# Two-layer graph attention: one vector's row by way of DRAM, one PSUM bank given to v alone, and another order of work

**Profiler page.** The page is one execution under the profiler, slowest core; times in us unless marked ns, Lnnn a source line. Parts: engine busy times, 40 slices in busy tenths (PEclk is TensorE's granted clock), DMA queues, the critical chain, the costliest instruction groups (busy, mean ns, idle before and its releaser), DMA issues.

```text
span 2050.4 us, 54225 instructions
## 1 busy us (share of the span) xinstructions
PE 2008.6 (98%) x17423; PEld 1266.3 (62%) x17423; DVE 1703.5 (83%) x4152; ACT 1607.2 (78%) x4491; POOL 1434.0 (70%) x1416
## 2 busy tenths in 40 slices
PE   6999999999999999999999999999999999999995
PEld 4666666666666666666666666666666666666652
DVE  8888888888888888888888888888888888888886
ACT  5778877877887787788788778778877877887775
POOL 2767776776777677677767767776776777677674
PEclk9999999999999999999999999999999999999998
DMA  6545554554554455455445555544554554555553
GB/s 201 127 112 126 138 121 116 138 131 115 130 134 120 116 138 130 115 131 135 118 118 138 128 115 131 137 116 118 136 129 115 133 136 115 120 137 127 107 106 88
DMA packets 611642, 258.30 MB, mean 126 GB/s; under 512 B 545040, under 2 KB 561424, under 8 KB 610960
## 3 DMA queue, kind: packets, MB, share of 16 engines
q1 hardware_dynamic: 611600, 257.78, 52.9%
HBM read 89.92 MB, written 33.55 MB: 60 GB/s over the span
## 4 chain that ended last, share of the span: by engine, by line
PE 97%; DVE 1%; DMA 1%; ACT 0%; issue 0%; POOL 0%; POOLq 0%; SPq 0%; DVEq 0%
PE ps_qk_b L698 6%; PE ps_qk_b L699 5%; PE ps_qk_b L701 5%; PE ps_qk_a L698 5%; PE ps_qk_a L699 5%; PE ps_qk_a L701 5%; PE ps_v_edge L698 5%; PE ps_o L698 5%; PE ps_v_edge L701 5%; PE ps_v_edge L699 5%; PE ps_o L699 5%; PE ps_o L701 5%; PE ps_whh L698 5%; PE ps_whh L701 5%; PE ps_whh L699 5%; PE ps_scores L740 5%
## 5 line engine op out<-in xcount | busy, mean ns | idle before, releaser
L510 POOL TENSOR_TENSOR qk_lo<-qk,qk_hi 128x512 f16<-128x512 f32 x256 | 323.0, 1281 | 175.4 <-DVE qk_hi L1300 175.3
L990 ACT ACTIVATE probs<-probs,neg_max 128x128 f32<-128x128 f32 x1024 | 396.5, 408 | 0.8 <-DVE neg_max L1350 0.8
L547 POOL TENSOR_TENSOR edge_relu<-edge_relu,barred 128x128 f32<-128x128 f32 x128 | 116.1, 907 | 389.8 <-ACT edge_relu L948 389.7
L1330 DVE CUSTOM_DVE_ANT_0 scrap<-ps_whh,a_row,undo 128x512 f32<-128x512 f32 x256 | 191.3, 747 | 137.7 <-ACT wh_hi L1006 137.7
L554 POOL TENSOR_TENSOR p_parts<-probs,p_parts 128x512 f16<-128x512 f32 x256 | 292.7, 1161 | 7.0 <-ACT p_parts L1015 7.0
L539 POOL TENSOR_TENSOR probs<-probs,row_inv_scaled 128x512 f32<-128x512 f32 x256 | 266.5, 1042 | 1.5 <-DVE row_inv_scaled L1407 1.5
L990 ACT ACTIVATION_READ_ACCUMULATOR probs<-probs,neg_max 128x1 f32 x1024 | 213.1, 208 | 0.0
L698 PE MATMUL ps_o<-woT_lo,ctxT_hi 128*128 128x512 f16 x512 | 195.1, 381 | 3.6 <-DVE ctxT_lo L1292 3.6
L698 PE MATMUL ps_whh<-w1T_lo,h2T 128*128 128x512 f16 x512 | 194.1, 379 | 2.3 <-DMA h2T<-h_parts 2.3
L699 PE MATMUL ps_o<-woT_hi,ctxT_lo 128*128 128x512 f16 x512 | 195.1, 381 | 0.0
L698 PE MATMUL ps_v_edge<-wvT_lo,h1T 128*128 128x512 f16 x512 | 194.1, 379 | 0.0
(11 more groups left out here) (129 smaller groups left out, 6201.0 us busy)
## 6 DMA issues: line engine op xcount, KB each, us to landing
x_norm<-in_x SPq DMA_DIRECT2D x128, 256.0 KB, 3.0
x_res<-in_x SPq DMA_DIRECT2D x128, 256.0 KB, 2.8
out<-y SPq DMA_DIRECT2D x128, 256.0 KB, 2.6
adj_sb<-in_adj SPq DMA_DIRECT2D x128, 128.0 KB, 2.7
h1T<-h_parts SPq DMA_TRANSPOSE x128, 3.4
pT<-p_parts SPq DMA_TRANSPOSE x128, 4.5
h2T<-h_parts SPq DMA_TRANSPOSE x128, 3.5
w_raw<-in_WkT SPq DMA_DIRECT2D x1, 1024.0 KB, 5.7
```

The lines of the kernel that those rows point to most:

```text
L510: nc.gpsimd.tensor_tensor(qk_lo[at], qk[:, f0:f0 + 2], qk_hi[at], ALU.subtract).then_inc(done, 1)
L990: ins = nc.scalar.activation(probs[:, u % 2, h], probs[:, u % 2, h], ACT.Exp, bias=neg_max[:, u % 2, h:h + 1], accum_out=row_sum[:, u % 2, ...
L1330: nc.vector.tensor_tensor_reduce(out=scrap[:], in0=ps_wh[:], in1=a_row[:, half], scale=(undo[:, 3:4], undo[:, 6:7])[half], scalar=0.0, op0 ...
```

**Old kernel.**

| what | value |
|---|---|
| median of 3 runs | 2052.6 us (2052.18 to 2053.35) |
| profiled execution, own time | 2052.2 us |
| its span | 2050.4 us |
| mean granted TensorE clock | 0.996 |
| TensorE busy | 2008.6 us (98%) |
| VectorE busy | 1703.5 us (83%) |
| ScalarE busy | 1607.2 us (78%) |
| GpSimd busy | 1434.0 us (70%) |
| DMA, queue 1 | 257.78 MB, 52.9% of 16 engines |
| longest wait of TensorE in the trace | 9.9 us, in the ramp |

**Reference program.**

```python
h = maximum(layernorm(x), 0)                      # layer 0
q, k, v = h @ WqT + bq, h @ WkT + bk, h @ WvT + bv
p = softmax(q @ k.T * SCALE * (adj + adj))        # per head
x = x + (p @ v) @ WoT + bo
h = maximum(layernorm(x), 0)                      # layer 1
Wh = h @ W
e = leaky_relu(Wh @ a[:512] + (Wh @ a[512:]).T, 0.2)   # Wh1 column + Wh2 row
att = softmax(where(adj > 0.5, e, -9e15), axis=1)
x = x + elu(att @ Wh)
```

**Patch.** Wh1 is stored from its column to a DRAM row of 128 values and loaded back to all partitions, in two buffers. The transposing product, its waits and the shared use of v's bank go away. The order of every engine's slot is another one; on TensorE context and scores now follow each other. The orders of ramp and drain are changed in the same manner (left out below but for the first loads). `at = n(u)` is the same address, kept in a register.

```diff
         wh_lo = sb("wh_lo", [P, 2, E], F16)
-        wh1 = sb("wh1", [P, 1])
+        wh1 = sb("wh1", [P, 2])
+
+        wh1_row = sb("wh1_row", [P, 2, S])
+        wh1_rows = nc.dram_tensor("wh1_rows", [2, P], F32).ap()
         wh2 = sb("wh2", [P, 2])
         edge_relu = sb("edge_relu", [P, S])
...
-        ps_v = bank("ps_v_edge")
+        ps_v = bank("ps_v")
         ps_wh = bank("ps_whh")
         ps_o = bank("ps_o")
         ps_d = bank("ps_ctx_hout")
-        edge_ps = ps_v[:, 0:S]
 
 
...
         wh2_made = sem("wh2_made")
-        edge_psum = sem("edge_psum")
+        wh1_out = [sem(f"wh1_out{j}") for j in range(2)]
...
+            def store_wh1(u):
+
+                if has(u):
+                    sp.wait_ge(wh1_made, n(u + 1))
+                    sp.dma_start(wh1_rows[u % 2].rearrange("(p b) -> p b", b=1), wh1[:, u % 2:u % 2 + 1])\
+                      .then_inc(wh1_out[u % 2], 16)
+
+            def load_wh1_row(u):
+                if has(u):
+                    sp.wait_ge(wh1_out[u % 2], n(16 * (u // 2 + 1), 32))
+                    sp.dma_start(wh1_row[:, u % 2], wh1_rows[u % 2].rearrange("(a p) -> a p", a=1).to_broadcast([P, S]))\
+                      .then_inc(wh1_row_in[u % 2], 16)
+
...
             def ramp():
                 load_x_norm(0)
+                load_w(0)
                 load_bias_columns()
-                load_w(0)
-                load_adj(0)
                 load_x_norm(1)
+                load_x_res(0)
                 load_x_norm(2)
                 load_w(1)
                 h1_split(0)
...
             def slot(t):
+
+                for k in (1, 2, 7, -5):
+                    n(t + k)
+                store_wh1(t - 4)
+                load_wh1_row(t - 4)
                 h2_split(t - 3)
                 load_x_res(t + 1)
                 turn_h2(t - 3)
-                store_y(t - 6)
                 h1_split(t + 4)
                 load_adj(t + 2)
                 turn_h1(t + 4)
                 probs_split(t - 1)
                 load_x_norm(t + 7)
                 turn_probs(t - 1)
+                store_y(t - 5)
...
             def slot(t):
-                result(t - 6)
-                edges_bar(t - 4)
                 probs_low(t - 1, 0)
                 probs_low(t - 1, 1)
+                edges_bar(t - 4)
                 qk_low_a(t)
                 qk_low_b(t)
                 rstd_1(t + 5)
                 rstd_2(t - 2)
+                result(t - 5)
                 probs_over_sum(t, 0)
+                probs_over_sum(t, 1)
                 x_and_bias(t - 1)
-                probs_over_sum(t, 1)
 
...
-            def values(u, edges_of):
-
+            def values(u):
                 if has(u):
                     if u == 0:
                         pe.wait_ge(w_lo_part, W_PARTS * 3)
                         pe.wait_ge(h1_turned[0], 16)
                     else:
                         pe.wait_ge(v_lo_made, n(u))
-                    if has(edges_of):
-                        pe.wait_ge(leaky_made, n(edges_of + 1))
                     buf, s0 = u // 2 % 2, (u % 2) * S
                     split_product(ps_v[:], lambda c: h1T[:, buf, 0, c, s0:s0 + S], lambda c: h1T[:, buf, 1, c, s0:s0 + S],
                                   lambda c: wT_hi["v"][:, c], lambda c: wT_lo["v"][:, c], C).then_inc(v_psum, 1)
...
                     split_product(ps_d[:], lambda c: att_hi[:], lambda c: att_lo[:],
                                   lambda c: wh_hi[:, u % 2], lambda c: wh_lo[:, u % 2], 1).then_inc(hout_psum, 1)
 
-            def edges(u, values_of):
-
-                if has(u):
-                    pe.wait_ge(wh1_made, n(u + 1))
-                    if has(values_of):
-                        pe.wait_ge(v_lo_made, n(values_of + 1))
-                    elif u >= 1:
-                        pe.wait_ge(leaky_made, n(u))
-
-                    pe.matmul(edge_ps, wh1[:, 0:1].to_broadcast([P, P]), ident[:], is_transpose=True,
-                              start=True, stop=True).then_inc(edge_psum, 1)
-
...
             def slot(t):
-                wh_product(t - 4)
+                pair_turned(t)
+                project_qk(t, 0, qk_a_psum, qk_a_made)
+                context(t - 2, h_of=t - 6)
                 scores(t)
-                pair_turned(t)
                 project_qk(t, 2, qk_b_psum, qk_b_made)
-                context(t - 2, h_of=t - 6)
-                edges(t - 4, values_of=t + 1)
-                project_qk(t, 0, qk_a_psum, qk_a_made)
                 o_product(t - 2)
+                values(t + 2)
                 h_product(t - 5, context_of=t - 2)
-                values(t + 2, edges_of=t - 4)
+                wh_product(t - 3)
 
...
             def edges_relu(u):
                 if has(u):
-                    act.wait_ge(edge_psum, n(u + 1))
+                    act.wait_ge(wh1_row_in[u % 2], n(16 * (u // 2 + 1), 32))
                     act.wait_ge(wh2_made, n(u + 1))
                     if u >= 1:
                         act.wait_ge(leaky_made, n(u))
-                    nc.scalar.activation(edge_relu[:], edge_ps, ACT.Relu, bias=wh2[:, u % 2:u % 2 + 1],
+                    nc.scalar.activation(edge_relu[:], wh1_row[:, u % 2], ACT.Relu, bias=wh2[:, u % 2:u % 2 + 1],
                                          scale=1.0 - ALPHA).then_inc(edge_relu_made, 1)
...
             def slot(t):
-                wh_high(t - 4)
-                norm_1(t + 4)
-                norm_2(t - 3)
-                norm_2_high(t - 3)
-                context_high(t - 2)
+                probs_high(t - 1, 0)
                 att_high(t - 5)
-                norm_1_high(t + 4)
-                probs_high(t - 1, 0)
-                edges_relu(t - 4)
                 probs_high(t - 1, 1)
                 evacuate_qk(t, 2, qk_b_psum, qk_b_lo_made, qk_b_made)
                 evacuate_qk(t, 0, qk_a_psum, qk_a_lo_made, qk_a_made)
+                edges_relu(t - 4)
                 scores_exp(t)
                 h_relu(t - 5)
-                values_high(t + 2)
                 h_exp(t - 5)
                 edges_exp(t - 4)
+                wh_high(t - 3)
+                values_high(t + 2)
+                norm_1(t + 5)
+                norm_1_high(t + 5)
+                context_high(t - 1)
+                norm_2(t - 2)
+                norm_2_high(t - 2)
...
-                            dve.wait_ge(edge_psum, n(u))
                             dve.wait_ge(wh2_made, n(u))
+                        if u >= 2:
+
+                            dve.wait_ge(leaky_made, n(u - 1))
                     else:
                         dve.wait_ge(wh1_made, n(u + 1))
-                    dst, done = (wh2[:, u % 2:u % 2 + 1], wh2_made) if half else (wh1[:, 0:1], wh1_made)
+                    dst, done = (wh2[:, u % 2:u % 2 + 1], wh2_made) if half else (wh1[:, u % 2:u % 2 + 1], wh1_made)
                     nc.vector.tensor_tensor_reduce(out=scrap[:], in0=ps_wh[:], in1=a_row[:, half],
                                                    scale=(undo[:, 3:4], undo[:, 6:7])[half],
                                                    scalar=0.0, op0=ALU.mult, op1=ALU.add, accum_out=dst).then_inc(done, 1)
...
 
 
                     dve.wait_ge(edge_barred, n(u + 1))
-                    nc.vector.scalar_tensor_tensor(out=leaky[:], in0=edge_ps, scalar=ALPHA, in1=edge_relu[:],
+                    nc.vector.scalar_tensor_tensor(out=leaky[:], in0=wh1_row[:, u % 2], scalar=ALPHA, in1=edge_relu[:],
                                                    op0=ALU.mult, op1=ALU.add).then_inc(leaky_made, 1)
 
...
                 if has(u):
+                    dve.wait_ge(adj_in[u % TURNS], n(16 * (u // TURNS + 1), 16))
                     if u >= TURNS:
...
             def slot(t):
-                shifted(t + 4, 0, rstd1, shift1, h1_made)
-                times_a(t - 4, 0)
-                shifted(t - 3, 1, rstd2, shift2, h2_made)
-                times_a(t - 4, 1)
-                att_inverse(t - 5)
-                scores_mask(t)
-                norm_1_stats(t + 5)
-                norm_1_stats_done(t + 5)
-                context_low(t - 2)
-                h2_low(t - 3)
-                att_low(t - 5)
                 h1_low(t + 4)
-                scores_max(t)
-                edges_leaky(t - 4)
                 wh_low(t - 4)
                 residual(t - 2)
                 high_part(t, 0, qk_a_made, qk_a_hi_made)
+                high_part(t, 2, qk_b_made, qk_b_hi_made)
                 barred_pairs(t)
-                high_part(t, 2, qk_b_made, qk_b_hi_made)
-                variance(t + 5, 0, aggr1, var1)
+                edges_leaky(t - 4)
                 norm_2_stats(t - 2)
                 norm_2_stats_done(t - 2)
+                norm_1_stats(t + 5)
+                norm_1_stats_done(t + 5)
                 edges_max(t - 4)
+                variance(t + 5, 0, aggr1, var1)
                 row_inverse(t)
                 variance(t - 2, 1, aggr2, var2)
```

(238 more changed lines are left out.)

284 lines of the change are left out of this document (111 added, 173 removed).

**After the run.** Slower: a run takes 38.7% more time than it did.

The changed kernel takes 2846.8 us (median of 4 runs, 2842.1 to 2850.2) against 2052.4 us before: a ratio of 1.387, 95% interval 1.385 to 1.389. It is 794 us slower, 6.2 us per array, where 30 us less was forecast.

A forecast was written before the change was run, and what follows sets the result against it. The prediction took TensorE, busy 98% of the span, to set the time: 2052.6 us, less 33 for its slots, plus 4 for the drain, less 1 for the ramp, plus 1 for new waits, about 2023 us; range 2012 to 2042.

The forecast's parts named there:

- TensorE's part: TensorE's slot: no transpose saves 0.16 us, one form change fewer 0.10 us; 0.26 us per array, about 33 us in all.
- the price of the two transfers: Store and load of Wh1, one behind the other: 5.3 us for both, from a store's 2.6 us to land.
- In the loop this should be hidden: Loop: the 5.3 us of transfers fit within the 15.6 us between Wh products, Wh1 having most of a slot.
- The opposite case that the forecast named: SyncE's wait delays the transposes: 0.35 us per slot reaching TensorE returns 45 us, giving 2068 us; chance of slower 0.09.
- VectorE was misjudged: Engines other than TensorE, at most 83% busy, would stay under 86% in the shorter slot.
- The end of the drain: Last chain: 5.3 us of transfers replace 0.97 us from transpose start to relu, about 4 us longer.
- The ramp: Start of the kernel: K's weights asked for before the biases may give back 1 us.

**Why the prediction was wrong.**

The forecast was 2023 us, and 2846.8 us was measured. The main cause is the store of Wh1: 128 values of 4 bytes, one from each partition, into one stretch of 512 bytes in DRAM. It takes 9.5 to 9.8 us to land near the end of the program, where little else is in flight, and SyncE waits 7.7 us for it in the mean. With the same values written 512 bytes apart from each other (and the row read from an input) it took 1.42 us in that place, and the kernel 2067.2 us: 780 of the 794 us.

**TensorE's part was right.** The forecast took 0.16 us per array for the transposing product and 0.10 us for one change of the array's form, together 0.26 us. Where nothing else held TensorE up (values spread, and two GpSimd instructions cut to an eighth), the slot was 15.34 us instead of 15.59 us, 0.25 us less, and the kernel took 2031.6 us.

**The failed step is the price of the two transfers.** The forecast read 2.6 us from the store of y, whose rows go to addresses of their own, and put 5.3 us for store and load. The store alone took 9.5 us near the end of the program, and the load 4.8 us in the median. A duration from a row holds for the form of transfer in that row.

**"In the loop this should be hidden" failed with it.** The forecast compared a latency with the length of a slot. What counts is the ring: Wh1, store, load, and then in each engine's order to the next array's store, both by the transposes of h2 that SyncE issues behind the load and by the relu of the edges. Over 100 slots of the loop it is 8.1 us from store to load and 13.6 us from load to the next store, together 21.7 us, which is the slot. With the values spread the two were 1.8 and 13.9 us, 15.7 us. In the slow kernel TensorE waited 542.6 us for the transposed h2. Behind such a wait, in the turn that was read, the granted clock was 0.50, and Wh's product took 4.29 us (4.5 us in the mean of 100 arrays) instead of 2.59 us in the same order at full clock. My estimate from these figures is that the lower clock in Wh is some 240 us of the 794.

**The opposite case that the forecast named pointed the right way, at a wrong price.** It had SyncE's wait delay the transposes and put 0.35 us per slot, 2068 us in all; the wait was 7.7 us in the mean. It is also not the whole: with the wait and the load moved behind the transposes the kernel took 3347 us, since the row came later still. And with the row taken from elsewhere and no wait for the store it took 2338.8 us: the transposes of h2 behind the packed store land in 6.9 us instead of 3.5 us, and ScalarE waits 325.5 us for the row.

**VectorE was misjudged.** The forecast kept it under 86% busy. With the quick store it was at 96%: three instructions that run beside GpSimd's now lasted 1.13 to 1.20 us instead of 0.24 to 0.35 us, 2.7 us per array. Two of them mostly began beside none before, and the new order puts them there. The third, the leaky relu, ran beside one before as well, in 120 of 128 arrays, and took 0.28 us; it read Wh1's row from PSUM then and reads it from SBUF now. Cutting two GpSimd instructions to an eighth brought VectorE to 82% and took 35.6 us off; how much of that comes from their finishing sooner wasn't tried. The Trainium skill, page "SBUF — State Buffer", section "Who interferes with whom", says that a VectorE instruction with two inputs in SBUF contends with a GpSimd instruction that reads SBUF, and calls the ports that they share an exclusive lock; the trace agrees for the leaky relu, 0.28 us before and 1.20 us then.

**The ends.** The end of the drain was put at 4 us more. With the quick store the last store and load take 1.42 and 2.85 us; with the packed one, 9.79 and 5.10 us. In the kernel of 2031.6 us it is 33.4 us less from the first product of Wh to the last than before (33 us was forecast), and 5.1 us more behind the last. The ramp, forecast to give back 1 us, gave nothing: the first product of Wh starts at 85.55 us in the changed kernel and at 83.93 us before. In the kernel of 2031.6 us it starts at 91.35 us, against 85.72 us with the values spread alone, so 5.6 of the 8.5 us over the forecast belong to that experiment, which also clears the shortened outputs in the ramp (3.51 and 0.95 us of GpSimd).

**What to carry to other kernels.**

Before a small transfer goes into a loop, look at where its writes land and not only at its bytes: a column of 4-byte values packed into 512 bytes of DRAM cost 9.5 us here, and 1.42 us with the values spread. Then add up the ring, from one array's value to the next one's through every in-order queue, and compare that with the slot. A VectorE instruction whose input moves from PSUM to SBUF, or that a new order puts beside a GpSimd instruction, can be held up by it (0.28 us became 1.20 us here); read the mean durations of small VectorE instructions after such a change.

**What the runs showed of the hardware.**

- The time of a DRAM store of 128 values of 4 bytes depends on their addresses: 9.45 and 9.79 us when packed into 512 bytes, 1.42 us at 512 bytes' distance, both near the end of the drain. The Trainium skill, page "DMA: Bandwidth & Descriptors", section "Specifications", says that below 512 bytes the DMA engine does a read-modify-write; the spread store has writes of 4 bytes as well and was quick, so here smallness alone is not the cost. That packed writes wait for one another is my reading of it; which distance is enough wasn't tried.
- A slow store delays what follows: where SyncE didn't wait for it, the transposes took 5.0 and 6.9 us to land instead of 3.4 and 3.5 us.
- For 8 us of the wait the share of the DMA engines in the records was 0.00. All packets of the slow store are over by 1411.2 us in the turn that was read, and SyncE issues the load behind it at 1420.08 us; the quick store's 144 packets lie between 2050.9 and 2051.2 us, and the load behind it is issued at 2051.59 us. So the slow part lies behind the packets, and a slow transfer need not show as a busy queue.
- A VectorE instruction of 128x128 with one input in PSUM and one in SBUF took 0.28 us beside a GpSimd instruction, and 1.20 us with both in SBUF. One with a single input in SBUF (`barred`) was held up as well, 1.13 us instead of 0.24 us.
